# TensorE's order within a group of edges, and a placement in 32-column parts

### What does this kernel compute?

```python
h1  = x @ aw_W + aw_b                                  # per node
C   = 0.5 * (cos(edge_weight * (PI / CUTOFF)) + 1)     # per edge
Wf  = ssp(ssp(edge_attr @ m1_W + m1_b) @ m2_W + m2_b) * C[:, None]
msg = h1[src] * Wf                                     # ssp(v) = softplus(v) - log(2)
agg = segment_sum(msg, dst, num_segments=n_nodes)      # the scatter
out = ssp(agg @ o1_W + o1_b) @ o2_W + o2_b
y   = layernorm(x + out)
```

### What does the change do?

TensorE's order in step s becomes: `m2` of group s in one piece, `m1` of group s+2, step one of group s-2, the placement of group s-3. The placement's two matmuls over 128 weight columns become eight over 32 columns each, in the four column tiles side by side. The selection matrices get four buffers instead of two, the copy on ScalarE moves behind the first layer's logarithm and one group later, and VectorE adds windows of group s-4 instead of s-2; its clamp of the second layer moves ahead of the first selection instruction and its clamp of the first layer ahead of the other two. Cut to its core:

```diff
-        place = sb("place", [P, 2, WIN])
-        own_sel = sb("own_sel", [P, 2, TILES, TWIN])
+        place = sb("place", [P, 4, WIN])
+        own_sel = sb("own_sel", [P, 4, TILES, TWIN])
...
 # ScalarE, step
                     ln2(s - 1, k - 1)
-                if fits and (not edge or 0 <= s - 2 < NG):
-                    copy_tiles(s - 2, k - 2)
                 if not edge or s + 1 < NG:
                     ln1(s + 1, k + 1)
+                if fits and (not edge or 0 <= s - 3 < NG):
+                    copy_tiles(s - 3, k - 3)
...
 # TensorE
             def m1(g, k, c, fits=True):
-                if positive(g - 3):
-                    pe.wait_ge(agg_added, g - 3)
+                added = g - 5 if fits else g - 4
+                if positive(added):
+                    pe.wait_ge(agg_added, added)
+                if fits and positive(g - 4):
+                    pe.wait_ge(tiles_copied, g - 4)
...
             def sum_tiles(g, k, messages, u1_busy, tail):
                 pe.wait_ge(msg_ready, messages)
+                if tail:
+                    pe.wait_ge(tiles_copied, g - 1)
                 if u1_busy:
-                    pe.wait_ge(a1_ready, g + 3)
+                    pe.wait_ge(a1_ready, g + 4)
...
-                    last = nc.tensor.matmul(tile_sum[b][j * TWIN:(j + 1) * TWIN, :], own_sel[:, b, j, :],
+                    last = nc.tensor.matmul(tile_sum[(k + 1) % 2][j * TWIN:(j + 1) * TWIN, :], own_sel[:, k, j, :],
...
             def place_tiles(g, k, tail):
                 for h in range(KF):
-                    last = nc.tensor.matmul(win_sum[b][:, h, :], tiles_sb[:, b, h * P:(h + 1) * P], place[:, b, :],
-                                            start=True, stop=True, skip_group_check=True)
+                    for f in range(0, P, TWIN):
+                        last = nc.tensor.matmul(win_sum[b][f:f + TWIN, h, :], tiles_sb[:, b, h * P + f:h * P + f + TWIN],
+                                                place[:, k, :], start=True, stop=True, skip_group_check=True)
...
 # TensorE, step
-                if mid:
-                    m2(s, k, 0, halves)
-                if end and fits:
-                    sum_tiles(s - 2, k2, messages, u1_busy=mid)
-                if mid:
-                    m2(s, k, 1, halves, (0,))
-                if end and fits:
-                    place_tiles(s - 2, k2)
-                if mid:
-                    m2(s, k, 1, halves, (1,))
-                if not edge or s + 2 < NG:
-                    m1(s + 2, (k + 2) % UNROLL, q + (k + 2) // UNROLL)
+                if not edge or s < NG:
+                    m2(s, k, halves=edge and s == NG - 1)
+                if not edge or s + 2 < NG:
+                    m1(s + 2, (k + 2) % UNROLL, q + (k + 2) // UNROLL, fits)
+                if end and fits:
+                    sum_tiles(s - 2, k2, messages, busy, tail)
+                if fits and (not edge or 0 <= s - 3 < NG):
+                    place_tiles(s - 3, (k - 3) % UNROLL, tail)
...
 # VectorE, step
-                if mid and fits:
-                    match_own(s - 1, (k - 1) % UNROLL)
                 if mid:
                     clamp2(s - 1, k - 1)
                 if mid and fits:
+                    match_own(s - 1, (k - 1) % UNROLL)
+                if not edge or s + 1 < NG:
+                    clamp1(s + 1, k + 1)
+                if mid and fits:
                     place_own(s - 1, (k - 1) % UNROLL)
                     weigh_own(s - 1, (k - 1) % UNROLL)
-                if not edge or s + 1 < NG:
-                    clamp1(s + 1, k + 1)
+                if add:
+                    add_own(s - 4, win_sum[k % 2], start)
                 if mid:
                     filt(s - 1, k - 1)
-                if end and fits:
-                    add_own(s - 2, win_sum[k % 2], start)
                 if not edge or s + 1 < NG:
                     act1(s + 1, k + 1)
```

More of the change, by code:

```diff
@@ L403, in copy_tiles @@
                     act.wait_ge(win_done, g - 1)
-                nc.scalar.activation(tiles_sb[:, b, :], tile_sum[b], ACT.Copy).then_inc(tiles_copied, 1)
+                nc.scalar.activation(tiles_sb[:, b, :], tile_sum[(k + 1) % 2], ACT.Copy).then_inc(tiles_copied, 1)
             def step(s, k, fits):
@@ L441, in edges @@
                 if fits:
-                    copy_tiles(NG - 2, NG - 2)
+                    copy_tiles(NG - 3, NG - 3)
                 for half in range(2):
@@ L445, in edges @@
                 if fits:
+                    copy_tiles(NG - 2, NG - 2)
                     copy_tiles(NG - 1, NG - 1)
@@ L513, in h1, with m1 @@
                 last.then_inc(h1_done, 1)
-            def m1(g, k, c):
+            def m1(g, k, c, fits=True):
                 b = k % 2
                 pe.wait_ge(att_loaded[k // 2], c * 16 + 16)
-                if positive(g - 3):
-                    pe.wait_ge(agg_added, g - 3)
+                added = g - 5 if fits else g - 4
[3 more added lines that the diff above has]
+                    pe.wait_ge(tiles_copied, g - 4)
                 for h in range(KF):
@@ L527, in m1, with m2 @@
                 last.then_inc(m1_done, 1)
-            def m2(g, k, h, halves, tiles=(0, 1)):
+            def m2(g, k, halves):
                 b = k % 2
[L532 to L542, removed]
@@ L544, in sum_tiles @@
-            def sum_tiles(g, k, messages, u1_busy):
-                b = k % 2
+                pe.wait_ge(a1_ready, g + 1)
+                pe.wait_ge(bias_laid, g + 1)
+                for h in range(2):
+                    for j in range(2):
+                        for kf in range(KF):
+                            e0 = h * GE + kf * HE + j * P
+                            last = nc.tensor.matmul(u2[b][:, h, j * F:(j + 1) * F], a1[:, b, e0:e0 + P],
+                                                    m2_sb[:, kf, :], start=False, stop=(kf == KF - 1),
+                                                    skip_group_check=True)
+                    if h == 1 or halves:
+                        last.then_inc(m2_done, 1)
@@ L547, in sum_tiles @@
+            def sum_tiles(g, k, messages, u1_busy, tail):
                 pe.wait_ge(msg_ready, messages)
+                if tail:
+                    pe.wait_ge(tiles_copied, g - 1)
                 if u1_busy:
-                    pe.wait_ge(a1_ready, g + 3)
+                    pe.wait_ge(a1_ready, g + 4)
                 pe.wait_ge(sel_ready, g + 1)
                 for j in range(TILES):
-                    last = nc.tensor.matmul(tile_sum[b][j * TWIN:(j + 1) * TWIN, :], own_sel[:, b, j, :],
+                    last = nc.tensor.matmul(tile_sum[(k + 1) % 2][j * TWIN:(j + 1) * TWIN, :], own_sel[:, k, j, :],
@@ L553, in sum_tiles, with place_tiles @@
                                             msg[:, k, j * F:(j + 1) * F], start=True, stop=True, skip_group_check=True)
                 last.then_inc(msg_read, 1)
-            def place_tiles(g, k):
+            def place_tiles(g, k, tail):
                 b = k % 2
+                if tail:
+                    pe.wait_ge(agg_added, g - 1)
                 pe.wait_ge(tiles_copied, g + 1)
@@ L569, in window @@
                     for j in range(TILES):
-                        last = nc.tensor.matmul(win_sum[k % 2][:, h, :], msg[:, k, j * F + h * P:j * F + (h + 1) * P],
+                        last = nc.tensor.matmul(win_sum[(k + 1) % 2][:, h, :],
+                                                msg[:, k, j * F + h * P:j * F + (h + 1) * P],
                                                 sel[:, k % 2, j, :], start=(j == 0), stop=(j == TILES - 1))
@@ L594, in step @@
                 edge = isinstance(s, int)
-                mid = not edge or s < NG
                 end = not edge or 0 <= s - 2 < NG
-                halves = edge and s == NG - 1
                 messages = s if edge and s - 2 == NG - 1 else s - 1
-                k2 = (k - 2) % UNROLL
-                if mid:
-                    m2(s, k, 0, halves)
+                tail = edge and s + 2 >= NG
+                k2, busy = (k - 2) % UNROLL, not edge or s + 1 < NG
+                if not edge or s < NG:
+                    m2(s, k, halves=edge and s == NG - 1)
+                if not edge or s + 2 < NG:
+                    m1(s + 2, (k + 2) % UNROLL, q + (k + 2) // UNROLL, fits)
                 if end and fits:
-                    sum_tiles(s - 2, k2, messages, u1_busy=mid)
+                    sum_tiles(s - 2, k2, messages, busy, tail)
                 if end and not fits:
-                    all_windows(s - 2, k2, messages, u1_busy=mid)
-                if mid:
-                    m2(s, k, 1, halves, (0,))
-                if end and fits:
-                    place_tiles(s - 2, k2)
-                if mid:
-                    m2(s, k, 1, halves, (1,))
-                if not edge or s + 2 < NG:
-                    m1(s + 2, (k + 2) % UNROLL, q + (k + 2) // UNROLL)
+                    all_windows(s - 2, k2, messages, busy)
```

(40 more changed lines are left out.)

### What does the profiler show before the change?

One profiled execution on the slowest core, in us unless ns is written; L12 is line 12 of the kernel. 1 busy time (PEld: TensorE's weight loads), 2 busy tenths in 40 slices (PEclk: granted clock), 3 DMA queues, 4 the chain that ended last, 5 costly groups with the idle time before them and its releaser, 6 DMA issues.

```text
span 727.6 us, 13587 instructions
## 1 busy us (share of the span) xinstructions
PE 692.1 (95%) x4015; PEld 487.8 (67%) x4016; DVE 633.1 (87%) x1095; ACT 601.5 (83%) x691; POOL 529.8 (73%) x554
## 2 busy tenths in 40 slices
PE   6999999999999999999999999999999999985892
PEld 5776766677777677677776677777677677752572
DVE  5479989999999999999999999999999999982685
ACT  2189989999999999999999999999999999970474
POOL 3088888888888888888888888888888888889000
PEclk9999999999999999999999999999999999996997
DMA  8634384334343434343433434343434333320012
GB/s 282 214 107 118 107 284 134 115 105 118 102 115 104 119 101 119 104 115 103 120 104 112 115 107 116 101 116 105 117 101 120 104 115 105 105 87 10 21 59 97
DMA packets 40758, 83.80 MB, mean 115 GB/s; under 512 B 8228, under 2 KB 19647, under 8 KB 40743
## 3 DMA queue, kind: packets, MB, share of 16 engines
q0 software_dynamic: 19968, 54.55, 26.1%
q1 hardware_dynamic: 20775, 29.07, 13.1%
HBM read 77.11 MB, written 6.48 MB: 115 GB/s over the span
## 4 chain that ended last, share of the span: by engine, by line
POOL 59%; issue 23%; PE 7%; DMA 3%; DVE 3%; POOLq 2%; ACT 1%; SPq 1%; ACTq 0%; DVEq 0%
POOL msg L334 55%; POOL idx_now L321 4%; PE psum L664 3%; DMA msg<-h_table,idx_now 2%; PE psum L676 2%; PE psum L511 2%; DMA xT_sb<-in_xT 1%; POOLq L321 1%; DVE a L940 0%; POOLq L330 0%; DVE stats L955 0%; ACT z L482 0%; DVE e L932 0%; POOLq L342 0%; ACT e L460 0%
## 5 line engine op out<-in xcount | busy, mean ns | idle before, releaser
L334 POOL DMA_INDIRECT msg<-h_table,idx_now x416 | 473.5, 1138 | 112.2 <-issue 95.7
L538 PE MATMUL psum<-m_sb,a 128*128 128x256 f32 x1664 | 436.5, 395 | 2.1 <-ACT psum L389 1.2
L538 PEld LDWEIGHTS psum<-m_sb,a 128*128 128x128 f32 x1664 | 291.3, 190 | 105.9 <-issue 43.7
L396 ACT ACTIVATE e<-e,half_one 128x1024 f32<-128x1024 f32 (+1 forms) x105 | 119.8, 1142 | 51.4 <-DVE e L777 51.4
L786 DVE SCALAR_TENSOR_TENSOR e<-psum,e 128x1024 f32<-128x1024 f32 (+1 forms) x105 | 127.5, 1214 | 26.9 <-ACT e L396 26.1
L794 DVE TENSOR_TENSOR msg<-e,msg 128x1024 f32<-128x1024 f32 (+1 forms) x105 | 127.1, 1210 | 4.5 <-DMA msg<-h_table,idx_now 4.4
L758 DVE SCALAR_TENSOR_TENSOR a<-psum,e 128x1024 f32<-128x1024 f32 x104 | 126.6, 1217 | 1.3 <-ACT e L375 1.2
L375 ACT ACTIVATE e<-e,half_one 128x1024 f32<-128x1024 f32 x104 | 118.3, 1138 | 5.6 <-DVE e L750 5.6
L524 PE MATMUL psum<-att,m_sb 64*128 64x256 f32 x832 | 117.7, 402 | 0.0
L370 ACT ACTIVATE e<-psum 128x1024 f32<-128x1024 f32 x104 | 106.5, 1024 | 12.5 <-PE psum L524 11.2
L389 ACT ACTIVATE psum<-m_bias 128x1024 f32<-128x1024 f32 x104 | 106.9, 1028 | 3.7 <-PE psum L638 3.5
(11 more groups left out here) (71 smaller groups left out, 333.1 us busy)
## 6 DMA issues: line engine op xcount, KB each, us to landing
att<-in_attrT SPq DMA_DIRECT2D x52, 256.0 KB
msg<-h_table,idx_now POOLq DMA_INDIRECT x416
z<-in_x SPq DMA_DIRECT2D x1, 3200.0 KB, 15.2
h_table<-h_sb SPq DMA_DIRECT2D x12, 256.0 KB, 3.2
out<-z SPq DMA_DIRECT2D x5, 512.0 KB
xT_sb<-in_xT SPq DMA_DIRECT2D x1, 1152.0 KB, 9.8
xT_sb<-in_xT SPq DMA_DIRECT2D x2, 512.0 KB, 6.0
xT_sb<-in_xT SPq DMA_DIRECT2D x1, 1024.0 KB, 7.4
```

What stands on the lines that cost most here:

```text
L334: pool.indirect_dma_start(msg[:, k, j * F:(j + 1) * F], None, h1_table, bass.IndirectOffsetOnAxis(idx_now[:, k, j:j + 1], 0))\
L396: nc.scalar.activation(part(e2[:, b, :], half), part(e2[:, b, :], half), ACT.Ln, bias=half_one[:, 0:1], scale=0.5).then_inc(ln2_done, 1)
L538: last = nc.tensor.matmul(u2[b][:, h, j * F:(j + 1) * F], a1[:, b, e0:e0 + P], m2_sb[:, kf, :], start=False, stop=(kf == KF - 1), skip_gro ...
```

### How fast was the old version?

| what | value |
|---|---|
| time, median of 3 runs | 727.63 us (727.33 to 730.45) |
| the profiled execution | 729.44 us, span 727.6 us |
| busy over the span | TensorE 692.1 us (95%), its weight loads 487.8, VectorE 633.1 (87%), ScalarE 601.5 (83%), GpSimd 529.8 (73%) |
| chain that ended last | GpSimd 59%, issue 23%, TensorE 7%, DMA 3%, VectorE 3% |
| gathers (L334, GpSimd) | 416, 473.5 us busy, 1138 ns each |
| granted TensorE clock, 100 to 600 us | 1.00 of full speed |
| last message of the edge loop (L794) | waited 2.30 us for its gather, began at 657.29 us |

### Did it help?

The edit saved 5.2% of the run time.

The changed kernel takes 689.77 us (688.7 to 690.37, four runs), the kernel before 727.48 us in the same comparison: a ratio of 0.9475, with a 95% interval of 0.9458 to 0.9493, 38 us less. The forecast was 702 us in a range of 688 to 728.

A forecast was written before the change was run, and what follows sets the result against it. TensorE was taken to bound the edge loop at 5.93 us a group; 0.4 saved at boundaries less 0.1 for the placement, held to 5.65 to 5.70 by VectorE and ScalarE, saves 25 us: 702 us, range 688 to 728.

The forecast's parts named there:

- TensorE set the pace: In the edge loop TensorE sets the pace: one group takes 5.93 us of its time with no visible pause.
- three boundary costs: In TensorE's queue, six boundaries become four, one between like tiles; about three costs of 0.12 to 0.15 us go, 0.4 us.
- three of 0.34: Before second-layer weight loads the loader idles about 1.0 us a group, some 0.34 at each of three re-entries; one re-entry remains.
- the placement grow from 0.39 to 0.48 us: On TensorE, the placement's four instructions become sixteen at 0.03 us each, 0.48 us, so 0.1 us of the saving comes back.
- the next limits: Behind TensorE, VectorE (5.56 us busy in a group) and ScalarE (5.44) are close, so a group takes 5.65 to 5.70 us.
- a microsecond aside for the longer lag at the end: At the end, the longer lag of the placement costs perhaps a microsecond.
- The danger that GpSimd's gathers keep their pace: GpSimd leads the chain of waits with 59%; if its gathers keep today's pace, the time stays near 727 us.
- the forecast of 25 us: Over the edge loop, about 0.25 us saved in each of some 100 groups: 25 us.

### Why was the prediction right, and where its size was off?

The main cause: TensorE set the time of a group, and its queue was shortened from 5.93 to 5.51 us (all groups of 300 to 400 us), 0.25 of it in the second layer that is no longer cut, 0.11 in step one and 0.05 in the placement. Two pieces of evidence tie the time to this. Giving the placement back its full width, with nothing else touched, put the group at 5.73 us and the kernel at 709.5 us. Moving step one between the halves of the first layer, the same matmuls with two more changes of tile shape, put the group at 5.95 us (some 0.1 us of the rise is a wait) and the kernel at 734.6 us, more than the 727.5 before the change.

The boundaries between tile shapes show in the weight loader's timeline, one group of the kernel before, then one after; the tile shape stands behind the names (`128*128`, `64*128`, `128*32`), idle time in square brackets:

```profile
404.03 1.59 PEld L538 LDWEIGHTS psum<-m_sb,a 128*128 128x128 f32 x8 [0.33 <-DVE a L758]
405.95 0.16 PEld L552 LDWEIGHTS psum<-msg,own_sel 128*32 128x32 f32 x8 [0.33 <-issue]
406.52 0.73 PEld L538 LDWEIGHTS psum<-m_sb,a 128*128 128x128 f32 x4 [0.41 <-issue]
407.28 0.63 PEld L562 LDWEIGHTS psum<-place,tiles_sb 128*128 128x128 f32 x4
407.83 0.73 PEld L538 LDWEIGHTS psum<-m_sb,a 128*128 128x128 f32 x4
408.89 0.73 PEld L524 LDWEIGHTS psum<-att,m_sb 64*128 64x128 f32 x8 [0.33 <-issue]
```

```profile
405.37 0.73 PEld L528 LDWEIGHTS psum<-att,m_sb 64*128 64x128 f32 x8 [0.33 <-issue]
406.43 0.16 PEld L557 LDWEIGHTS psum<-msg,own_sel 128*32 128x32 f32 x8 [0.33 <-issue]
406.67 0.46 PEld L570 LDWEIGHTS psum<-place,tiles_sb 128*32 128x32 f32 x16
407.22 3.32 PEld L542 LDWEIGHTS psum<-m_sb,a 128*128 128x128 f32 x16
```

VectorE's timeline in the same group of the kernel before has two waits, ahead of the second layer's maximum and ahead of the window's sum; the second is too short for the view to mark:

```profile
405.90 0.69 DVE L750 TENSOR_SCALAR e<-e 128x1024 f32<-128x1024 f32 x1
406.83 1.22 DVE L786 SCALAR_TENSOR_TENSOR e<-psum,e 128x1024 f32<-128x1024 f32 x1 [0.25 <-ACT e L396]
408.18 0.29 DVE L804 TENSOR_TENSOR agg<-agg,psum 128x128 f32 x1
```

Point by point:

- The prediction had TensorE set the pace: right. VectorE's new order of its clamps and selection instructions (the window's sum stayed in its old place), put alone into the old kernel, halved ScalarE's wait for the clamp (8.6 to 4.6 us in 100 us) and left the time at 726.9 us.
- The prediction let three boundary costs of 0.12 to 0.15 us go, some 0.4 us, as six boundaries between stages became four, one of them between like tiles. The size came out, 0.25 us in the second layer and 0.11 in step one, 0.37 before rounding; the count behind it did not. The old placement at full width had the second layer's shape on both sides, so the shape changed four times in a group and now changes three times, one change fewer. The loader's re-entries into the second layer with a visible wait were two, of 0.33 and 0.41 us, and not three of 0.34; the rest of its 1.0 us a group was gaps of 0.03 us between single loads. The starts of the matmuls show what was saved. In a row, second-layer matmuls start 0.216 us apart; the last one ahead of another shape takes 0.31 us, the first one behind another shape 0.32, and the first one behind the old placement 0.27. So the cut at step one cost the second layer 0.20 us and the cut at the placement 0.06, and step one saved 0.11 us by running into its own shape. Three unequal savings, one of them at a boundary that was no change of shape, stand in the place of three equal ones; that they add up to the same 0.4 us was in part luck.
- The Trainium skill, "TensorEngine Tiling (Array Packing)", Key Properties, says that a change of the tiling mode drains TensorE, while a change of tile does not. The trace agrees as far as the second layer lost some 0.1 us on either side of a change of shape and nothing ahead of the old placement; the loader's 0.33 to 0.41 us show at the other changes, but between the narrow placement and the second layer it idled only 0.09 us. The number of changes alone does not give the time: with the full-width placement in the new order the shape also changes three times, and a group took 0.22 us more.
- The prediction had the placement grow from 0.39 to 0.48 us, 0.03 an instruction: this step failed. It shrank to 0.34 us. With one part of the eight left in, the other seven left out, it still took 0.21 us, so the other fourteen instructions cost 0.13 us, 9 ns each. Of the 0.34 us, 0.15 pass between the start of its last matmul and the second layer's first, with sixteen instructions as with two. The Trainium skill, "TensorE: Matmul & The Clock Gate", Part 1, gives about 25 ns as the least distance from one matmul's start to the next; with four tiles side by side the trace shows starts 7 ns apart within a set of four, and 56 ns from one set's start to the next set's, so here the measurement decides.
- The prediction took VectorE, 5.56 us busy in a group, and ScalarE for the next limits and so expected 5.65 to 5.70 us: this failed too. VectorE's records overlap by about 0.1 us when its instructions run back to back: after the change the second layer's maximum starts at 408.78 us and lasts 1.22, but the next instruction starts at 409.91. In front of a wait that tenth counts as busy, so the idle time of the records (0.37 us a group before) understates the waits. From start to start they were 0.55 us before: the first layer's clamp took 0.93 us to the next instruction instead of 0.60 after the change, and the second layer's maximum 1.35 instead of 1.13. So VectorE's nine instructions need some 5.38 us, and in the run with one part of the placement they took just that, without a gap.
- What the prediction left out is that TensorE's gain needs VectorE's new order. With the old order in the changed kernel the time was 707.8 us: ScalarE waited 0.38 us a group for the clamp and VectorE for ScalarE, 0.25 us by the records and 0.33 from start to start, and with VectorE's 5.38 us that makes the 5.71 us a group took. The order is worth nothing alone and 18 us with the rest.
- The prediction set a microsecond aside for the longer lag at the end: not seen. From the last group's second layer to the first product behind the edge loop it took 665.31 - 646.79 = 18.5 us before and 628.06 - 610.44 = 17.6 after.
- The danger that GpSimd's gathers keep their pace did not come true: a gather's mean fell from 1138 to 1062 ns and GpSimd's share of the chain from 59% to nothing. Where the placement on TensorE alone was put back to full width, GpSimd followed it to 5.73 us a group, with a mean of 1112 ns. Leading the chain did not mean setting the pace: with VectorE's order alone changed the chain went from GpSimd's 59% to TensorE's 82%, and the time stayed.

The sum: the range held the time, 2 us inside its lower end, but the forecast of 25 us was a third too small, because the placement's term had the wrong sign and the limit by VectorE was not there. By groups, 0.42 us in about 100 groups would be 42 us. Some 5 us went back near 100 us, where the 3.2 MB load of `z` meets the gathers: a message waited 4.01 us for its gather (2.12 us before the change), TensorE stood still for 3.75 us and its granted clock was 0.83 from 100 to 120 us, 1.00 before. From one second layer to the second after it, 97.58 to 115.33 us, it took 17.75 us, 6.7 more than two groups; before, the one disturbed group took 7.87 us, 1.9 more. That the transfer causes this was read from the two traces; no run moved it.

### What carries over to other kernels?

Compare the tile shapes on both sides of every boundary in TensorE's queue before counting it as a cost, and put stages of one shape side by side; cutting a stage into narrow parts paid there and cost where the parts stood between full-width matmuls (20 us gained in one place, 10 lost in the other). Before shortening the engine that sets the pace, look at the small waits between the engines behind it: here one that cost nothing before would have taken half of the gain. Busy time from overlapping records is no floor for an engine; add up start to start over a stretch without waits.

### What did the runs show of the hardware?

Sixteen matmul instructions of 32 weight columns and 64 moving columns, four tiles side by side, took 0.34 us with the passage to the next stage, two of them 0.21 us. Of the four gathers in a group of the kernel before, two took 0.95 us and two longer, 1.43 us at 404.31 and 1.25 at 406.19 for instance; VectorE's clamps ran from 404.93 to 405.62 and from 405.90 to 406.59. From 300 to 400 us GpSimd showed no wait for TensorE before or after, and yet its group shortened from 5.93 to 5.51 us with the others'. In the program a gather waits until step one has read the buffer it fills; with VectorE's old order in the changed kernel that wait shows, 5.5 us in the same stretch. What else passes between GpSimd and the other engines there was not isolated.
